# Sharing constants and row buffers between the six stages of a decoder kernel, and moving waits and loads across their boundaries

## The chip, the cores and the metric

The kernel runs on one core of a Trainium2 chip. The time is the device time of one execution of the whole program in microseconds (us). Three executions of the kernel before took 2789.03, 2781.17 and 2781.28 us; their median, 2781.28, is the time before. One more execution was recorded by the profiler.

## What is computed

A decoder works on x of shape 16 x 256 x 256 (batch, rows, width) with a context of the same shape, in float32. Six sublayers follow one another, each as `x = layernorm(x + f(x))`:

```python
x = _layernorm(x + _L0_attn_ref(x, ...))                     # differential causal self attention
x = _layernorm(x + _L0_xattn_ref(x, ctx_1024, ctx_1024, ...))  # cross attention, 16 heads
x = _layernorm(x + _L0_ffn_ref(x, ...))                      # mixture of experts
x = _layernorm(x + _L1_attn_ref(x, ...))                     # state space layer
x = _layernorm(x + _L1_xattn_ref(x, ctx_1024, ctx_1024, ...))  # causal cross attention
x = _layernorm(x + _L1_ffn_ref(x, ...))                      # feed forward with low-rank parts
```

The self attention has 32 query heads of width 16 on 8 key heads; two softmaxes per output head are subtracted, the second times a lambda made of `exp(sum(lambda_q1 * lambda_k1)) - exp(sum(lambda_q2 * lambda_k2))`. The cross attentions project queries from x and keys and values from the context; the second has a causal mask and biases on queries, keys and values. The mixture of experts sends each row to 2 of 8 gated experts by the sigmoid of a router's logits, beside a shared expert. The state space layer is a convolution, a scan over the rows and a gated norm. The last sublayer sums two weighted feed forward experts that share their large weights.

## The kernel before

The six sublayers are six stages of one program: self, cross, moee, ssm, causal and ffn (`decoder`, L3481 to L3501). A stage allocates its tiles in SBUF (names begin with the stage's), and then runs one block, in which each engine has its own stream of instructions and waits on semaphores for the others. TensorE (PE) multiplies, VectorE (DVE), ScalarE (ACT) and GpSimd (POOL) do the elementwise work, SyncE (SP) issues most transfers. Between stages x stands in HBM (`mid`, 16 batches of 256 x 256); only from cross to moee is it kept in SBUF (`kept_x`). Batches pass through a software pipeline: `Step` and `batches` say which batch an engine is at, with the first and last batches peeled off.

Every float32 product is made of three (L79 to L81): an operand is split into a rounded part `_hi` and the rest `_lo`, by a cast and a subtraction, on whichever engine the code names.

The end of a stage: SP waits for the stage's last stores (for cross and causal L380); then a barrier over all engines, a block in which GpSimd clears the stage's semaphores (`Memory.clear_semaphores`, L110 to L121), and another barrier. A stage's weights can be loaded while the stage before it runs, into two places that outlast the stages, `ahead_front` and `ahead_back` (the functions `*_ahead`, passed in as `ahead`).

The start of the self stage: SP issues the lambdas, the weights (128x1536 float32, 768 KB), the output weights, four constants (`ident`, `identb`, `mask`, `ones`), the next stage's weights and then the first x rows (128x2x256, 256 KB; L959 to L971). VectorE makes w_hi and w_lo of the weights (L1346, L1348), then the lambda, the output weights' two parts and the fill of `v_pad`, and only then the first x_lo (L1417). The weights, and later the output weights, pass through the tile `self_probs`, which is why rows on weights show that name. TensorE turns the first x rows (L1044) and projects. GpSimd fills key and query tiles (L1441), waiting for each fill before the next.

The start of cross and causal (`cross_attention`): SP issues the first context rows `c_t` (256 KB), the first x rows, the four constants again, the bias `bvo`, for causal also the bias columns `bqk` (L317 to L325), then the loads ahead, and, when GpSimd's fills are done, the second batch (L329, L330). VectorE makes w_hi and w_lo of all four weights at once (L666, L668; 128x2048) and fills `v_pad` (L670). GpSimd splits the first context (`split_context`, L754 and L756), then fills the eight parts of `stacks` (L763) and goes on to the lower half of the keys (`k_split`, L804). TensorE and ScalarE wait for all constants at their start:

```python
pe.wait_ge(consts_loaded, CONSTS * 16)
pe.wait_ge(w_hi_ready, 1)
pe.wait_ge(w_lo_ready, 1)
```

The start of moee (`expert_tiles`): SP loads ident, router, bias and a table (L1700); TensorE turns the kept rows (`scan`, L1730), ScalarE first splits the shared expert's weights (L1842, L1844) and then keeps the turned rows (L1833). At its end rows are gathered and scattered by transfers that GpSimd issues; ssm (`state_space`) loads nine constants and the shared rows (L2286 to L2291). In ffn, `FeedForwardInputs` (L3058) was loaded during causal, with an ident of its own; `RowNorm` (L124) holds the output tile.

The places named in the rows: `cross_misc` is the bank of TensorE's accumulators in which transposes and projections land, `cross_q_full` and the like are what is kept of them.

## Time and profile before

| what | us |
|---|---|
| median of three executions | 2781.28 |
| the profiled execution | 2787.02 |
| its span | 2784.9 |
| start of self, cross, moee, ssm, causal, ffn in the span | 0, 738.0, 1129.6, 1692.6, 2155.9, 2536.0 |
| TensorE's matmuls, busy | 2455.1 (88% of the span) |
| VectorE, busy | 1921.6 (69%) |
| GpSimd, busy | 1564.4 (56%) |
| ScalarE, busy | 1434.1 (51%) |

The span runs from the first to the last record of the profiled execution, whose own time is 2.1 us more. The starts of the stages are the first instructions behind the barriers, read from the timeline. Shares are means over stages that differ: TensorE is busy 339.8 of cross's 391.6 us, and 367.3 of ssm's 463.3.

### The profile page before, as it was taken

The page shows a single profiled execution, that of the slowest core. Times are in us where ns is not written, and L with a number is a line of the kernel's source. Part 1 is how long each engine was busy: PE and PEld are TensorE (multiplying, and loading weights), DVE is VectorE, ACT ScalarE, POOL GpSimd, SP SyncE. Part 2 cuts the span into 40 slices and gives each one's busy share as a digit, 9 for nine tenths or more (in the row PEclk, how much of TensorE's full clock was granted, in tenths as well). Part 3 has the DMA queues.
Part 4 walks back from the last instruction along what each step waited for, and adds up shares of the span by engine and source line. Part 5 has one row for each costly group of instructions (what it writes and reads, how often), then busy time and mean ns, then how long its engine had stood idle before and what let it go on. Part 6 is the DMA issues. An engine that isn't in the chain of part 4 may idle for free. (4 is left out here: it accounts for less than half of the span.)

```text
span 2784.9 us, 66303 instructions
## 1 busy us (share of the span) xinstructions
PE 2455.1 (88%) x24760; PEld 2025.6 (73%) x24760; DVE 1921.6 (69%) x3087; ACT 1434.1 (51%) x2247; POOL 1564.4 (56%) x1871
## 2 busy tenths in 40 slices
PE   4899999999599998798999994888896799996998
PEld 3677666676466665798999993677775577775998
DVE  2566666677358877263888885999985377775776
ACT  2566555565246665333665663656663356553333
POOL 3565665666334553036666664777764577763443
PEclk8899999999789999799999997999997799998999
DMA  7555555552377784124666663111100877751111
GB/s 180 130 146 130 141 142 127 142 147 68 93 202 202 196 207 103 36 73 148 215 229 220 230 218 116 46 31 46 31 12 21 231 209 202 214 146 35 57 56 49
DMA packets 229623, 364.07 MB, mean 131 GB/s; under 512 B 53536, under 2 KB 158752, under 8 KB 221856
## 3 DMA queue, kind: packets, MB, share of 16 engines
q1 hardware_dynamic: 208832, 281.87, 37.7%
q0 software_dynamic: 17376, 78.13, 8.0%
q8 instruction: 153, 2.51, 0.4%
q10 hardware_dynamic: 3200, 1.05, 0.2%
q14 instruction: 62, 0.51, 0.1%
HBM read 232.27 MB, written 133.69 MB: 131 GB/s over the span
## 5 line engine op out<-in xcount | busy, mean ns | idle before, releaser
L1243 ACT ACTIVATE self_probs<-self_score_ps 128x768 f32<-128x768 f32 x256 | 207.4, 810 | 217.7 <-PE self_score_ps L1145 214.4
L1451 POOL TENSOR_SCALAR_AFFINE_SELECT self_probs<-self_probs 128x512 f32<-128x512 f32 x256 | 167.2, 654 | 217.7 <-ACT self_probs L1243 215.1
L1372 DVE TENSOR_REDUCE self_neg_max<-self_max_ps 128x2 f32<-128x256 f32 x256 | 108.0, 422 | 227.6 <-PE self_max_ps L1131 224.5
L685 DVE TENSOR_REDUCE cross_neg_max<-cross_max_ps 128x4 f32<-128x1024 f32 x128 | 156.0, 1222 | 73.1 <-PE cross_max_ps L473 71.2
L601 ACT ACTIVATE cross_probs<-cross_score_ps 128x1024 f32<-128x1024 f32 x128 | 131.0, 1024 | 93.3 <-PE cross_score_ps L495 93.0
L1373 DVE TENSOR_REDUCE self_neg_max<-self_max_ps 128x2 f32<-128x512 f32 x256 | 174.2, 680 | 0.0
L2160 POOL TENSOR_TENSOR moee_h_lo<-moee_h,moee_h_hi 128x512 fp32r<-128x512 f32 x78 | 112.0, 1436 | 92.0 <-ACT moee_h_hi L1897 91.2
L3458 POOL TENSOR_TENSOR ffn_g_lo<-ffn_g_full,ffn_g_hi 128x512 fp32r<-128x512 f32 x64 | 82.2, 1284 | 129.0 <-ACT ffn_g_hi L3344 116.6
L1145 PE MATMUL self_score_ps<-self_q_stack,self_k_stack 49*128 49x128 f32 (+1 forms) x1024 | 131.6, 336 | 23.9 <-issue 10.2
L1897 ACT ACTIVATE moee_h_hi<-moee_h 128x512 fp32r<-128x512 f32 x110 | 69.5, 632 | 160.9 <-DVE moee_h L2063 160.9
L601 ACT ACTIVATE causal_probs<-causal_score_ps 128x768 f32<-128x768 f32 x128 | 103.8, 811 | 92.1 <-PE causal_score_ps L495 92.0
L79 PE MATMUL moee_g_ps<-moee_x_hi,moee_in_hi 128*128 128x256 f32 x440 | 132.1, 300 | 9.7 <-DVE moee_x_lo L2050 5.5
L1145 PEld LDWEIGHTS self_score_ps<-self_q_stack,self_k_stack 49*128 49x128 f32 x1024 | 79.1, 191 | 73.0 <-issue 40.1
L1125 PE MATMUL self_max_ps<-self_k_stack,self_q_stack 48*128 48x128 f32 (+1 forms) x1024 | 108.7, 292 | 26.4 <-POOL self_k_stack L1482 25.5
L2063 DVE TENSOR_TENSOR moee_h<-moee_u_ps,moee_silu 128x512 f32<-128x512 f32 x110 | 75.5, 686 | 80.9 <-PE moee_u_ps L81 76.5
L2103 POOL DMA_INDIRECT x_tiles<-kept_x,moek_slot x64 | 65.2, 1019 | 109.7 <-issue 104.9
L80 PE MATMUL moee_g_ps<-moee_x_lo,moee_in_hi 128*128 128x256 f32 x440 | 126.5, 287 | 0.0
L81 PE MATMUL moee_g_ps<-moee_x_hi,moee_in_lo 128*128 128x256 f32 x440 | 126.5, 287 | 0.0
L775 POOL TENSOR_SCALAR_AFFINE_SELECT causal_probs<-causal_probs 128x512 f32<-128x512 f32 x128 | 85.6, 669 | 71.8 <-ACT causal_probs L601 68.0
L79 PE MATMUL moee_y_ps<-moee_out_hi,moee_h_hi 128*128 128x256 f32 x440 | 125.2, 284 | 0.7 <-DVE moee_out_lo L2015 0.7
L79 PE MATMUL moee_u_ps<-moee_x_hi,moee_in_hi 128*128 128x256 f32 x440 | 125.5, 285 | 0.0
L81 PE MATMUL moee_u_ps<-moee_x_hi,moee_in_lo 128*128 128x256 f32 x440 | 125.0, 284 | 0.0
(488 smaller groups left out, 9659.9 us busy)
## 6 DMA issues: line engine op xcount, KB each, us to landing
self_q<-self_q_split SPq DMA_DIRECT2D x48, 512.0 KB, 3.2
self_q_raw<-self_q SPq DMA_DIRECT2D x32, 768.0 KB, 7.4
cross_stacks<-cross_qk SPq DMA_DIRECT2D x64, 384.0 KB
causal_stacks<-causal_qk SPq DMA_DIRECT2D x64, 384.0 KB
moe_y_tiles<-moee_y SPq DMA_DIRECT2D x55, 256.0 KB, 2.4
x_tiles<-zeros SPq DMA_DIRECT2D x16, 624.0 KB, 4.5
moee_xT<-x_tiles SPq DMA_DIRECT2D x39, 256.0 KB, 7.2
cross_qk<-cross_k_split SPq DMA_DIRECT2D x16, 512.0 KB, 3.9
```

Source lines behind the costliest of these rows:

```text
L79: pe.matmul(out, a[0], b[0], start=start, stop=False, **kw)
L80: pe.matmul(out, a[0], b[1], start=False, stop=False, **kw)
L81: return pe.matmul(out, a[1], b[0], start=False, stop=stop, **kw)
L601: nc.scalar.activation(probs[i // 2][:, a, :, lo:], score_ps[:, :, lo:], ACT.Exp, scale=HD ** -0.5).then_inc(prob_ready, 1)
L685: last = dve.tensor_reduce(neg_max[p][:, tile, :, col % 4, :], bank[:].rearrange("p a (q k) -> p a q k", q=QT), AX.X, ALU.max, negate=True)
L1125: last = pe.matmul(max_ps[i % 2][:, ab, q * S:q * S + (q + 1) * P], q_stack[rows, 4 * tile + c, q * P:(q + 1) * P], k_stack[p][rows, tile, ...
L1145: last = pe.matmul(score_ps[:, ab, j * S + k * P:(j + 1) * S], k_stack[p][rows, tile, k * P:(k + 1) * P], q_stack[rows, 4 * tile + c, k * P:],
L1243: nc.scalar.activation(probs[g % 4][:, a, :, P:], score_ps[:, :, P:], ACT.Exp, scale=HD ** -0.5).then_inc(prob_ready, 1)
L1372: dve.tensor_reduce(neg_max[:, tile, :, c, 0:1], bank[:, :, 0:P], AX.X, ALU.max, negate=True)
L1373: dve.tensor_reduce(neg_max[:, tile, :, c, 1:2], bank[:, :, S:2 * S], AX.X, ALU.max, negate=True).then_inc(max_kept, 1)
L1451: pool.affine_select(diagonal, diagonal, [[0, 2], [0, 2], [1, P]], ALU.is_ge, zero, base=0, channel_multiplier=-1).then_inc(prob_masked, 1)
L2160: pool.tensor_tensor(h_lo[p][f][:].rearrange("p j s -> p (j s)"), h[f][:], h_hi[p][f][:].bitcast(F32).rearrange("p j s -> p (j s)"), ALU.s ...
```

## The change

A new class `Lasting` holds what several stages use: the four constants, loaded once in the self stage, the two output tiles `y_out` and, for each stage, the semaphores that count its stores. No stage waits for its own stores at its end any more. The wait stands in the next stage: in cross and causal on SP behind the first two loads, in moee at SP's head and on TensorE, in ssm at SP's head, in ffn on SP behind its first load.

The first context of cross and causal, and causal's bias columns, are loaded a stage ahead behind the weights, into `ahead_front` and `ahead_back`. moee's table, router and bias are loaded during cross. At the start of cross and causal ScalarE makes the first c_hi and then the w_hi of queries, values and outputs; VectorE makes the keys' w_hi, c_lo and the keys' w_lo, and then the other three w_lo. GpSimd begins with its fills. TensorE waits for the keys' weights before the first key projection and for the others before the first query projection. The context of every second batch is then loaded over the first one, in `ahead_front` or `ahead_back`.

In the self stage the first x rows are issued ahead of the constants, VectorE's w_hi waits for the weights alone, the first x_lo (`lower_x`) stands right behind w_lo, and TensorE waits for the split weights behind its first transposes. The query tiles are filled in parts, and GpSimd waits for its fills once, behind the last.

What VectorE executes at the start of the program shows the last of these. L1346 and L1348 make w_hi and w_lo, L1357 to L1362 are on the output weights, L1417 is x_lo. Before:

```order
L1346 CAST self_w_hi<-self_probs 128x1536 [waits self_consts_loaded]
L1348 TENSOR_TENSOR self_w_lo<-self_probs,self_w_hi 128x1536 [waits self_w_hi_ready]
L1350 TENSOR_TENSOR self_lam<-self_lam_exp 128x1 [waits self_lam_exp_ready]
L1352 TENSOR_SCALAR self_lam<-self_lam 128x1 [waits self_lam_step]
L1354 SCALAR_TENSOR_TENSOR self_coef<-self_parts,self_lam 128x1 [waits self_lam_step]
L1357 TENSOR_SCALAR self_probs<-self_probs,self_coef 128x1024 [waits self_lam_step]
L1360 CAST self_wo_hi<-self_probs 128x1536 [waits self_coef_ready]
L1362 TENSOR_TENSOR self_wo_lo<-self_probs,self_wo_hi 128x1536 [waits self_w_hi_ready]
L1364 MEMSET self_v_pad 128x1024 x2
L1417 TENSOR_TENSOR self_x_lo<-self_misc,self_x_hi 128x512 [waits self_xhi_ready] x2
```

And in the changed kernel (line numbers are its own):

```order
L1381 CAST self_w_hi<-self_probs 128x1536 [waits self_w_loaded]
L1383 TENSOR_TENSOR self_w_lo<-self_probs,self_w_hi 128x1536 [waits self_w_hi_ready]
L1387 TENSOR_TENSOR self_x_lo<-self_misc,self_x_hi 128x512 [waits self_xhi_ready]
L1393 TENSOR_TENSOR self_lam<-self_lam_exp 128x1 [waits self_lam_exp_ready,self_consts_loaded]
L1395 TENSOR_SCALAR self_lam<-self_lam 128x1 [waits self_lam_step]
L1397 SCALAR_TENSOR_TENSOR self_coef<-self_parts,self_lam 128x1 [waits self_lam_step]
L1400 TENSOR_SCALAR self_probs<-self_probs,self_coef 128x1024 [waits self_lam_step]
L1403 CAST self_wo_hi<-self_probs 128x1536 [waits self_coef_ready]
L1405 TENSOR_TENSOR self_wo_lo<-self_probs,self_wo_hi 128x1536 [waits self_w_hi_ready]
L1407 MEMSET self_v_pad 128x1024 x2
```

The first x_lo passed the lambda, the output weights and the fill of `v_pad`, and the wait for the constants moved from w_hi to the lambda.

On SP, from the end of self into cross, the last stores go out with `mid<-self_y_out`, `L848` is the end of the block, and the loads of cross follow. Before:

```order
L1015 DMA mid<-self_y_out 128x2x256 [waits self_out_ready] x2
L848 UNCONDITIONAL_BRANCH [waits self_stored1,self_stored0]
L315 UNCONDITIONAL_BRANCH [waits barrier_Pool_Activation_PE_DVE_SP_release]
L317 DMA cross_c_t<-ctx_t 128x2x256
L318 DMA cross_x_tok<-mid 128x2x256
L319 DMA cross_ident<-ident 128x128
L320 DMA cross_identb<-identb 128x128
L321 DMA cross_mask<-mask 128x256
L322 DMA cross_ones<-ones 128x64
L323 DMA cross_bvo<-cross_b 128x512
L1547 DMA ahead_back<-experts_in 128x2048
L1548 DMA ahead_back<-experts_out 128x1024
```

And in the changed kernel:

```order
L1051 DMA mid<-lasting_y_out 128x2x256 [waits self_out_ready] x2
L889 UNCONDITIONAL_BRANCH
L347 UNCONDITIONAL_BRANCH [waits barrier_Pool_Activation_PE_DVE_SP_release]
L349 DMA cross_x_tok<-mid 128x2x256
L350 DMA cross_bvo<-cross_b 128x512
L1592 DMA ahead_back<-experts_in 128x2048 [waits lasting_stored_self_1,lasting_stored_self_0]
L1593 DMA ahead_back<-experts_out 128x1024
L1597 DMA kept_table<-moe_tables 128x512
L1597 DMA kept_router<-router 128x16
L1597 DMA kept_router_bias<-router_bias 128x8
L355 DMA cross_x_tok<-mid 128x2x256 [waits cross_zeroed]
```

The wait for the stores moved from the end of the block to behind two loads of the next; five loads are gone there, and three of the stage after it have come.

On VectorE at the start of cross, `ahead_front` holds the four weights (128x2048) and, in the changed kernel, the first context. Before:

```order
L666 CAST cross_w_hi<-ahead_front 128x2048 [waits ahead_cross_there]
L668 TENSOR_TENSOR cross_w_lo<-ahead_front,cross_w_hi 128x2048 [waits cross_w_hi_ready]
L670 MEMSET cross_v_pad 128x1024 x2
L733 TENSOR_TENSOR cross_x_lo<-cross_misc,cross_x_hi 128x512 [waits cross_xhi_ready,cross_consts_loaded,cross_v_zeroed]
L733 TENSOR_TENSOR cross_x_lo<-cross_misc,cross_x_hi 128x512 [waits cross_xhi_ready]
```

And in the changed kernel:

```order
L698 CAST cross_w_hi<-ahead_front 128x512 [waits ahead_cross_there]
L700 TENSOR_TENSOR cross_c_lo<-ahead_front,cross_c_hi 128x512 [waits cross_chi_ready]
L702 TENSOR_TENSOR cross_w_lo<-ahead_front,cross_w_hi 128x512 [waits cross_k_hi_ready]
L705 TENSOR_TENSOR cross_w_lo<-ahead_front,cross_w_hi 128x512 [waits cross_w_hi_ready]
L705 TENSOR_TENSOR cross_w_lo<-ahead_front,cross_w_hi 128x512 x2
L708 MEMSET cross_v_pad 128x1024 x2
L770 TENSOR_TENSOR cross_x_lo<-cross_misc,cross_x_hi 128x512 [waits cross_xhi_ready,cross_v_zeroed]
```

The cast and the subtraction over four weights became one over the keys' weights each, with c_lo, which GpSimd made before, between them.

The diff, cut to its core. The removed wait for stored semaphores at the end of a block, shown once, goes in self, cross, moee, ssm and causal alike.

```diff
+class Lasting:
+        m = Memory(nc, stack, "lasting")
+        self.y_out = [m.sb(f"y_out{i}", [P, QT, D]) for i in range(2)]
+        self.stored = {stage: m.sems(f"stored_{stage}_") for stage in ("self", "cross", "moee", "ssm", "causal")}
+        self.tables_there = m.sem("tables_there")
+    def load_constants(self, sp, loaded):
+        sp.dma_start(self.identb[:], self.a["identb"]).then_inc(loaded, 16)
+        sp.dma_start(self.mask[:], self.a["mask"]).then_inc(loaded, 16)
+        sp.dma_start(self.ones[:], self.a["ones"]).then_inc(loaded, 16)
+    def wait_stored(self, eng, stage, count=B):
+        for p in range(2):
+            eng.wait_ge(self.stored[stage][p], (count + 1 - p) // 2 * 16)
...
-            sp.dma_start(c_t[0][:], c_rows[0]).then_inc(c_loaded[0], 16)
             sp.dma_start(x_tok[0][:], x_rows[0]).then_inc(x_loaded[0], 16)
-            sp.dma_start(ident[:], consts["ident"]).then_inc(consts_loaded, 16)
-            sp.dma_start(identb[:], consts["identb"]).then_inc(consts_loaded, 16)
-            sp.dma_start(mask[:], consts["mask"]).then_inc(consts_loaded, 16)
-            sp.dma_start(ones[:], consts["ones"]).then_inc(consts_loaded, 16)
-            sp.dma_start(bvo[:], biases.partition_broadcast(P)).then_inc(consts_loaded, 16)
-            if has_qkv_bias:
-                sp.dma_start(bqk[:], bias_cols).then_inc(consts_loaded, 16)
+            sp.dma_start(bvo[:], biases.partition_broadcast(P)).then_inc(bvo_loaded, 16)
+            lasting.wait_stored(sp, before)
...
             run(sp, body)
-            for p in range(2):
-                sp.wait_ge(stored[p], B // 2 * 16)
...
-            pe.wait_ge(consts_loaded, CONSTS * 16)
-            pe.wait_ge(w_hi_ready, 1)
-            pe.wait_ge(w_lo_ready, 1)
...
                 pe.wait_ge(xhi_ready, st.done(3))
                 pe.wait_ge(xlo_ready, st.done(3))
+                if not st.has(2):
+                    pe.wait_ge(w_hi_ready, 1)
+                    pe.wait_ge(w_lo_ready, 1)
...
+                if not st.has(2):
+                    pe.wait_ge(k_hi_ready, 1)
+                    pe.wait_ge(k_lo_ready, 1)
...
-            act.wait_ge(consts_loaded, CONSTS * 16)
+            act.wait_ge(there, AHEAD * 16)
+            nc.scalar.activation(c_hi[0][:], c_t[0], ACT.Identity).then_inc(chi_ready, 1)
+            for i in (0, 2, 3):
+                last = nc.scalar.activation(w_hi[:, i], w_all[:, i], ACT.Identity)
+            last.then_inc(w_hi_ready, 1)
...
-            dve.wait_ge(w_there, 16)
-            dve.tensor_copy(w_hi[:], w_all).then_inc(w_hi_ready, 1)
+            dve.wait_ge(there, AHEAD * 16)
+            dve.tensor_copy(w_hi[:, 1], w_all[:, 1]).then_inc(k_hi_ready, 1)
+            dve.wait_ge(chi_ready, 1)
+            dve.tensor_tensor(c_lo[0][:], c_t[0], c_hi[0][:].bitcast(F32), ALU.subtract).then_inc(clo_ready, 1)
+            dve.wait_ge(k_hi_ready, 1)
+            dve.tensor_tensor(w_lo[:, 1], w_all[:, 1], w_hi[:, 1].bitcast(F32), ALU.subtract).then_inc(k_lo_ready, 1)
             dve.wait_ge(w_hi_ready, 1)
-            dve.tensor_tensor(w_lo[:], w_all, w_hi[:].bitcast(F32), ALU.subtract).then_inc(w_lo_ready, 1)
+            for i in (0, 2, 3):
+                last = dve.tensor_tensor(w_lo[:, i], w_all[:, i], w_hi[:, i].bitcast(F32), ALU.subtract)
+            last.then_inc(w_lo_ready, 1)
             for t in range(2):
                 dve.memset(v_pad[t][:], 0.0).then_inc(v_zeroed, 1)
             dve.wait_ge(v_zeroed, 2)
-            dve.wait_ge(consts_loaded, CONSTS * 16)
...
-                pool.wait_ge(c_loaded[p], (st.nth(3) + 1) * 16)
+                if st.parity(3) == 0:
+                    pool.wait_ge(c_loaded[p], st.nth(3) * 16)
+                else:
+                    pool.wait_ge(c_loaded[p], (st.nth(3) + 1) * 16)
...
-            split_context(Step(0, -3))
...
-            sp.dma_start(w_all, weights).then_inc(consts_loaded, 16)
+            sp.dma_start(w_all, weights).then_inc(w_loaded, 16)
+            sp.dma_start(x_tok[0][:], x_rows[0]).then_inc(x_loaded[0], 16)
+            sp.dma_start(ident[:], lasting.a["ident"]).then_inc(consts_loaded, 16)
             sp.dma_start(wo_all, w_out).then_inc(consts_loaded, 16)
-            sp.dma_start(ident[:], consts["ident"]).then_inc(consts_loaded, 16)
-            sp.dma_start(identb[:], consts["identb"]).then_inc(consts_loaded, 16)
-            sp.dma_start(mask[:], consts["mask"]).then_inc(consts_loaded, 16)
-            sp.dma_start(ones[:], consts["ones"]).then_inc(consts_loaded, 16)
+            lasting.load_constants(sp, consts_loaded)
             ahead(sp)
...
-            load(Step(0, -3), 3)
...
-            pe.wait_ge(consts_loaded, 6 * 16)
-            pe.wait_ge(w_hi_ready, 1)
-            pe.wait_ge(w_lo_ready, 1)
+            pe.wait_ge(consts_loaded, 5 * 16)
...
+                if not st.has(2):
+                    pe.wait_ge(w_hi_ready, 1)
+                    pe.wait_ge(w_lo_ready, 1)
...
-            dve.wait_ge(consts_loaded, 6 * 16)
+            dve.wait_ge(w_loaded, 16)
             dve.tensor_copy(w_hi[:], w_all).then_inc(w_hi_ready, 1)
             dve.wait_ge(w_hi_ready, 1)
             dve.tensor_tensor(w_lo[:], w_all, w_hi[:].bitcast(F32), ALU.subtract).then_inc(w_lo_ready, 1)
+            def lower_x(st):
+                dve.wait_ge(xhi_ready, st.done(3))
+                dve.tensor_tensor(x_lo[:].rearrange("p k s -> p (k s)"), misc[:],
+                                  x_hi[:].bitcast(F32).rearrange("p k s -> p (k s)"), ALU.subtract).then_inc(xlo_ready, 1)
+            lower_x(Step(0, -3))
+            dve.wait_ge(consts_loaded, 5 * 16)
...
-            fills = [(raw[:].bitcast(F32), 1.0) for raw in k_raw + q_raw] + [(neg_half[:], -0.5)]
-            for n, (what, value) in enumerate(fills):
-                pool.memset(what, value).then_inc(zeroed, 1)
-                pool.wait_ge(zeroed, n + 1)
+            pool.memset(neg_half[:], -0.5).then_inc(zeroed, 1)
+            for raw in k_raw:
+                pool.memset(raw[:].bitcast(F32), 1.0).then_inc(zeroed, 1)
+            for raw in q_raw:
+                for g in range(PARTS):
+                    pool.memset(raw[:, g * JQ // PARTS:(g + 1) * JQ // PARTS, :].bitcast(F32), 1.0).then_inc(zeroed, 1)
+            pool.wait_ge(zeroed, FILLS)
...
+        table, router, bias = routing
+        for dst, src in ((table[:], a["moe_tables"]), (router[:], a["router"]),
+                         (bias[:], a["router_bias"].partition_broadcast(P))):
+            sp.dma_start(dst, src).then_inc(lasting.tables_there, 16)
...
         sp.dma_start(attention_weights(back), a["cross1_w"]).then_inc(causal_there, 16)
+        sp.dma_start(first_context(back), context).then_inc(causal_there, 16)
+        sp.dma_start(bias_columns(back), a["cross1_cols"]).then_inc(causal_there, 16)
...
-            for dst, src in ((ident[:], consts["ident"]), (rw[:], router), (bias[:], router_bias.partition_broadcast(P)),
-                             (table[:], tables)):
-                sp.dma_start(dst, src).then_inc(loaded, 16)
+            lasting.wait_stored(sp, "cross")
             ahead(sp)
...
-            pe.wait_ge(loaded, 4 * 16)
+            pe.wait_ge(lasting.tables_there, 3 * 16)
+            lasting.wait_stored(pe, "cross")
...
+            lasting.wait_stored(sp, "moee", ALL_TILES)
             sp.dma_start(y_shared[0][:], y_rows[0]).then_inc(sh_loaded[0], 16)
-            for dst, src in ((ident[:], consts["ident"]), (triang[:], tri), (cw[:], conv_w), (cb[:], conv_b),
+            for dst, src in ((triang[:], tri), (cw[:], conv_w), (cb[:], conv_b),
                              (nw[:], norm_w), (dcol[:], d_cols), (wo_in, w_out)):
...
             sp.dma_start(x_tok[0][:], x_rows[0]).then_inc(x_loaded[0], 16)
+            lasting.wait_stored(sp, "causal")
...
             sp.dma_start(attention_weights(front[:]), a["cross0_w"]).then_inc(cross_there, 16)
+            sp.dma_start(first_context(front[:]), context).then_inc(cross_there, 16)
```

## Rows read from the trace of the kernel before

**Rows 1.** Timeline of TensorE, 0 to 25 us: start us, us, engine line op out<-in [idle before <-releaser].

```profile
12.78 1.09 PE L1044 MATMUL self_misc<-self_ident,self_x_tok 128*128 128x128 f32 x4 [12.78 <-DVE self_w_lo L1348]
19.45 0.55 PE L79 MATMUL self_misc<-self_x_hi,self_w_hi 128*128 128x256 f32 x1 [5.58 <-DVE self_x_lo L1417]
```

**Rows 2.** Timelines of VectorE, GpSimd and SyncE, 0 to 25 us.

```profile
9.51 1.22 DVE L1346 CAST self_w_hi<-self_probs 128x1536 fp32r<-128x1536 f32 x1 [4.47 <-DMA self_ones<-ones]
10.76 1.76 DVE L1348 TENSOR_TENSOR self_w_lo<-self_probs,self_w_hi 128x1536 fp32r<-128x1536 f32 x1
...
13.86 0.96 DVE L1360 CAST self_wo_hi<-self_probs 128x1536 fp32r<-128x1536 f32 x1
...
18.68 0.63 DVE L1417 TENSOR_TENSOR self_x_lo<-self_misc,self_x_hi 128x512 fp32r<-128x512 f32 x1
...
9.97 0.79 POOL L1441 MEMSET self_neg_half<- 128x2 f32 x1
...
1.74 0.43 SPq L961 DMA_DIRECT2D self_probs<-self_w  x1
```

**Rows 3.** Transfers issued at 0 to 14 us: queue, count, KB, median us to landing.

```profile
self_probs<-self_w SPq DMA_DIRECT2D x1, 768.0 KB, 4.8
...
self_parts<-coef_parts SPq DMA_DIRECT2D x1, 1.0 KB, 2.9
```

**Rows 4.** Timelines around the end of self (SPq: SyncE's queue).

```profile
734.69 0.38 SPq L1015 DMA_DIRECT2D mid<-self_y_out  x1
...
738.00 0.38 SPq L317 DMA_DIRECT2D cross_c_t<-ctx_t  x1
...
743.38 7.17 POOL L763 MEMSET cross_stacks<- 128x1024 f32 x8
...
746.06 0.58 PE L79 MATMUL cross_misc<-cross_c_hi,cross_w_hi 128*128 128x256 f32 x1 [15.49 <-DMA cross_bvo<-cross_b]
...
750.58 0.38 SPq L329 DMA_DIRECT2D cross_x_tok<-mid  x1
...
758.00 0.61 POOL L754 CAST cross_c_hi<-cross_c_t 128x512 fp32r<-128x512 f32 x1
```

**Rows 5.** By source line, SyncE's last waits: durations ns, first to last start us.

```profile
L848 SPq COMPARE_BRANCH  x1: 38/38/38, 736.9 to 736.9; - x1
...
L380 SPq EVENT_SEMAPHORE  x1: 17/17/17, 1128.5 to 1128.5; - x1
...
L380 SPq EVENT_SEMAPHORE  x1: 17/17/17, 2534.4 to 2534.4; - x1
```

**Rows 6.** Timeline of ScalarE at the start of moee.

```profile
1129.64 2.00 ACT L1842 ACTIVATE moee_in_hi<-ahead_back 128x1024 fp32r<-128x1024 f32 x2 [3.45 <-PEq L111]
1131.55 1.04 ACT L1844 ACTIVATE moee_out_hi<-ahead_back 128x1024 fp32r<-128x1024 f32 x1
...
1135.69 0.60 ACT L1833 ACTIVATE moee_xT<-moee_xT_ps 128x512 f32<-128x512 f32 x1 [3.10 <-PE moee_xT_ps L1730]
```

**Rows 7.** By source line, drains at the ends of moee and ssm.

```profile
L1580 POOLq DRAIN  x1: 7932/7932/7932, 1683.9 to 1683.9; - x1
...
L1580 SPq DRAIN  x1: 7/7/7, 1690.7 to 1690.7; - x1
...
L2186 POOLq DRAIN  x1: 5537/5537/5537, 2149.4 to 2149.4; - x1
...
L2186 SPq DRAIN  x1: 7/7/7, 2153.1 to 2153.1; - x1
```

**Rows 8.** Timelines at the start and the end of causal.

```profile
2155.92 0.38 SPq L317 DMA_DIRECT2D causal_c_t<-ctx_t  x1
...
2162.59 0.58 PE L79 MATMUL causal_misc<-causal_c_hi,causal_w_hi 128*128 128x256 f32 x1 [16.70 <-DMA causal_bqk<-cross_cols]
...
2532.31 0.38 SPq L370 DMA_DIRECT2D mid<-causal_y_out  x1
```

**Rows 9.** By tile, the first product of cross's key projections: ns, first to last start.

```profile
L79 PE MATMUL cross_misc<-cross_c_hi,cross_w_hi x64: 277/281/582, 746.1 to 1047.0; 128*128 128x256 f32 x64
```

138 lines of the change are left out of this document (66 added, 72 removed).

## The prediction

> **What bounds the kernel now.** The page comes first: TensorE is the busiest engine, over the whole span. But a change of this kind is not to be read from totals: the six stages stand one behind the other, and between two of them nothing runs. The timelines of the ends and beginnings show what a start waits for; the view by source line shows the sequencers' own instructions (drains, branches) at an end; the chain of waits covers only the last stage and helps little.
>
> At the program's start TensorE transposes the first rows at 12.78 and projects from 19.45 [rows 1]. The transposes wait for VectorE's w_lo (10.76 + 1.76), VectorE for the last of the constants (9.51), and x_lo, which the projection needs, stands on VectorE behind the output weights until 18.68 [rows 2].
>
> At the end of the first stage SP issues the last store at 734.69, for 0.38 us; its wait for that store ends at 736.9, and the next stage's first instruction starts at 738.00 [rows 4, 5]. There TensorE starts at 746.06, 8.06 us into the stage, released by the last constant [rows 4]. The fifth stage begins the same way: 2155.92, TensorE at 2162.59 [rows 8]. In the third, TensorE waits for the tables, while ScalarE begins at 1129.64 and makes the first kept tile at 1135.69 [rows 6].
>
> One boundary differs from the next in who is last. At the ends of the third and fourth stages GpSimd's drain lasts 7.93 and 5.54 us, until 1691.8 and 2154.9, while SP has waited out its stores and drained by 1690.7 and 2153.1 [rows 7].
>
> **The change part by part.** The sum is made against the profiled execution, 2787.0 us, which is 5.7 above the median, 2781.3. A gain is how much earlier the first dependent work of a stage starts; all after it moves along, since its loops are untouched.
>
> Program start. One more transfer, x_tok (256 KB), is ahead of the constants. 768 KB landed 4.8 us after issue, 1 KB 2.9 us [rows 3]; a third of the difference is 0.63, so the constants are there at 9.51 + 0.63 = 10.14 (bounds: nothing and 1.6, a third of the whole 4.8). TensorE no longer waits for the split weights there: transposes 1.09 [rows 1], ScalarE 0.60 (the same 128x512 form in [rows 6]), VectorE's x_lo 0.63, and 0.14 to TensorE as at 19.31 to 19.45 [rows 1, 2]: 12.60 instead of 19.45. The weights do not limit: they land at 1.74 + 4.8 = 6.54, a cast of 0.96 that may wait 0.9 for a fill, and 1.76 for w_lo end by 10.2 [rows 2, 3, 4]. The output weights follow later and are needed only by the first output. Gain **6.8** (5.9 to 7.5).
>
> First to second stage. SP does not wait for its last store: 736.9 less the issue's end at 735.07 is 1.8. That store is awaited by SP after two loads of the next stage and has landed by then. Inside the stage, weights and the first context are there. ScalarE makes c_hi (0.60) beside VectorE's key cast; then VectorE does c_lo and the keys' w_lo (0.63 each), with hand-overs of 0.14: TensorE at 2.1. But GpSimd now fills from the first moment, 8 fills in 7.17 us, 0.90 each [rows 4]. In the first stage a cast of 128x1536 took 1.22 while GpSimd filled and 0.96 while it did not, and the 128x2 fill behind it took 0.79 [rows 2]: one waits for the other. So I let the key cast wait one fill: 0.90 + 0.32 + 0.63 + 0.63 + 0.14 = 2.6. The start falls from 8.06 to 2.6, **5.45** (5.95 if nothing waits; 3.65 if all three VectorE instructions wait a fill). With the store **7.25**.
>
> The rule behind that row, in the Trainium skill, "SBUF — State Buffer", section "Who interferes with whom": VectorE's copies and casts in their two-port mode and GpSimd exclude each other for a whole instruction, whoever begins first, while a subtraction with two SBUF inputs is held up only by a GpSimd instruction that reads SBUF, which a fill does not. The trace agrees on the cast (1.22 against 0.96) and shows no subtraction beside a fill. By the rule the start is at 2.6; without it 2.1, and the sum 1.1 larger over the two stages.
>
> What is later there, and covered: the fills end some 7.5 us into the stage and SP's next loads, the bias and k_split's lower half stand behind them. The x rows of the second batch were issued at 750.58, 4.5 us after TensorE's start, with the context behind them, and will be 4.9 after it; GpSimd's split of that context, behind q_split, came at 758.00, 12 after it [rows 4]. Were that cover gone, a few tenths would show. The loads ahead (tables, router) ride behind x_tok and the bias; 1.5 MB of expert weights were there before.
>
> Second to third stage. Tables are loaded a stage ahead. TensorE itself awaits the stores of the kept rows, which land at 1128.5 [rows 5], so its transposes can end by 1129.7. But ScalarE first splits the shared weights until 1132.59, 2.95 after its start at 1129.64 [rows 6]. With the stage 1.8 earlier, that is 1130.8 instead of 1135.69 for the first kept tile. Gain **4.85** (4 if a wake-up costs more; not above, since ScalarE's work does not shrink).
>
> Third to fourth stage. The barrier waits for GpSimd's drain, not for SP [rows 7], so the removed wait is worth nothing: **0** (up to 1.7 if the drain itself follows the stores). One load fewer at the start and two more behind it are taken as nothing.
>
> Fourth to fifth. Again the drain: the stage begins where it did. Inside, 6.67 becomes 2.6 as in the second stage: **4.05** (bounds as there, and up to 1.8 more if the drain follows the stores).
>
> Fifth to sixth. SP's wait ends at 2534.4, its issue at 2532.69 [rows 5, 8]: **1.7**. The last stage's own wait stands behind its first load.
>
> Shared buffers and constants save no time beyond these loads. Sum: 6.8 + 7.25 + 4.85 + 0 + 4.05 + 1.7 = 24.65; 2787.0 becomes 2762.4, and on the median 2781.3 - 24.6 = **2756.7 us**.
>
> **The rivals.** *The drains follow the stores.* GpSimd's long drains occur only in the two stages in which it issues transfers itself, and end 1.1 and 1.8 us after SP's [rows 7]; should they track the stores, two boundaries give 1.7 and 1.8 more: 2753.2. Against it: the two differences are unequal, and the drains begin when GpSimd is through.
>
> *The first ramp is given back.* The first scores need rows sent through HBM and back; if these transfers, not the projections, set their start, the 6.8 are lost: 2763.5. For it speaks that 1.25 MB for the second stage now queue among them; against, that they were issued long before.
>
> *Every VectorE instruction waits for a fill* at both attention starts: 3.65 instead of 5.45, twice 1.8: 2760.3.
>
> *The ramps are all given back* because the second batch waits for loads that stand behind the fills: 6.8 + 5.45 + 4.05 = 16.3 go, and with the tables' loads late for the third stage 4.85 more, so 3.5 remain: 2777.8, no change that can be told. The loads' distance above speaks against it.
>
> *Slower.* The three attention loops could settle in another rhythm after a different start. The second stage's projections begin at 746.1 and end their run at 1047.0 over 15 periods, 20 us each [rows 9]. If each of the 48 batches loses 0.51 us, the gain is gone; at 0.69 the kernel is 8.3 slower, 2789.6. Nothing in the loops' code changes, and what ends their waits is TensorE and ScalarE, not the start.
>
> **How the numbers follow.** A measurement of this kernel can tell about 0.3% (8.3 us) from no change. Chances: my forecast 0.63; drains follow 0.12; first ramp given back 0.10; harsher fills 0.07; all given back 0.05; slower 0.03. The first four are faster: 0.92, 0.05 the same, 0.03 slower. The bounds of the terms reach 5.2 below and 5.4 above the forecast (2751.5 to 2762.1); with the second and third cases, and a microsecond or two for the runs' spread, 2750 to 2766.
>
> **What would show it.** Right: TensorE's first projection near 12.6; next stage's first SP instruction about 1.5 us after the last store's issue begins at the first, second and fifth boundaries, and unchanged after GpSimd's drain at the third and fourth; projections 2.1 to 2.6 us into both cross stages; the first kept tile about 3 us into the third. Wrong: a drain of GpSimd that ends earlier relative to its last work, a key product that starts later than 3 us, or the first exponential of a stage less early than its projections. If the loops' periods differ, the whole sum falls.

## The result and the profile after

The changed kernel takes **2766.98 us** (median of 4 executions, 2765.72 to 2768.09). Beside it, on the same chip, the kernel before took 2783.8 (4 executions, 2781.17 to 2789.03): a ratio of 0.9937, interval 0.9922 to 0.9951. So it is faster, as forecast, by 16.8 us where 24.65 were forecast, and 1 us outside the range (2750 to 2766).

| | before | after |
|---|---|---|
| the profiled execution, us | 2787.02 | 2768.09 |
| its span | 2784.9 | 2765.9 |
| first projection of self | 19.45 | 12.99 |
| first instruction of cross | 738.00 | 729.50 |
| first key product of cross | 746.06 | 733.00 |
| first kept tile of moee | 1135.69 | 1115.18 |
| first transfer of causal | 2155.92 | 2138.99 |
| first key product of causal | 2162.59 | 2141.60 |
| start of ffn | 2536.0 | 2516.92 |

The table by stage of the kernel after, cut at the first instruction of each stage (length us, busy us of each engine, granted clock, DMA share, GB/s):

```profile
0.00:729.50 729.50, 651.03 (x8032) 476.50 (x8032) 457.27 (x812) 394.03 (x594) 419.27 (x543) 0.95 0.55 130
729.50:1112.32 382.82, 334.12 (x3936) 240.97 (x3936) 270.80 (x344) 219.08 (x324) 173.32 (x248) 0.94 0.71 182
1112.32:1675.30 562.98, 531.38 (x4312) 526.02 (x4312) 393.55 (x428) 285.39 (x418) 303.95 (x302) 0.97 0.48 171
1675.30:2138.99 463.69, 367.64 (x2448) 308.28 (x2448) 384.85 (x701) 249.44 (x393) 311.91 (x322) 0.89 0.14 42
2138.99:2516.92 377.93, 338.00 (x4192) 253.58 (x4192) 246.24 (x472) 199.74 (x356) 254.00 (x375) 0.94 0.72 187
2516.92:2765.90 248.98, 229.25 (x1840) 219.81 (x1840) 175.95 (x338) 91.28 (x171) 98.27 (x85) 0.97 0.17 51
```

Before, the lengths were 738.0, 391.6, 563.0, 463.3, 380.1 and 248.9, at granted clocks of 0.94, 0.91, 0.96, 0.89, 0.93 and 0.98. The clock is no lower now than it was, but for 0.01 in the last stage, whose length did not change. The surprise stands in the third and fifth rows. moee makes its first kept tile 2.9 instead of 6.1 us into the stage, 3.2 sooner, and is as long as before; causal starts 2.6 instead of 6.67 into the stage, a head start of 4, ends 1.9 sooner behind its last work, and is only 2.2 shorter.

Followed from work to work, the starts gave what was summed, but for one: 6.46 at the first projection, 1.8 for the store of self, 4.56 (not 5.45) inside the start of cross, 4.8 from the last work of cross to moee's first kept tile, nothing at the two drains, 4.06 at causal, 1.9 at ffn: 23.6 of 24.65. Between these points the loops, whose code is the same, gave and took: cross from the first key product to the last exponential 2.6 shorter, moee from the first kept tile to the last copy **3.1 longer**, causal, counted as cross, **3.8 longer**; with a few tenths elsewhere that is 4.6 lost, and 19.0 left. The medians differ by 2.1 less, since the profiled execution of before stood 3.2 above the median of its 4 and that of after 1.1.

The start of the program as it is now, TensorE and then VectorE:

```profile
10.37 1.12 PE L1076 MATMUL self_misc<-lasting_ident,self_x_tok 128*128 128x128 f32 x4 [10.37 <-DMA lasting_ones<-ones]
12.99 0.55 PE L79 MATMUL self_misc<-self_x_hi,self_w_hi 128*128 128x256 f32 x1 [1.50 <-DVE self_x_lo L1387]
```

```profile
6.75 1.19 DVE L1381 CAST self_w_hi<-self_probs 128x1536 fp32r<-128x1536 f32 x1 [1.60 <-DMA self_probs<-self_w]
7.97 1.76 DVE L1383 TENSOR_TENSOR self_w_lo<-self_probs,self_w_hi 128x1536 fp32r<-128x1536 f32 x1
...
12.16 0.69 DVE L1387 TENSOR_TENSOR self_x_lo<-self_misc,self_x_hi 128x512 fp32r<-128x512 f32 x1 [2.42 <-ACT self_x_hi L1340]
...
729.55 2.11 DVE L698 CAST cross_w_hi<-ahead_front 128x512 fp32r<-128x512 f32 x1 [2.68 <-PEq L111]
731.58 0.67 DVE L700 TENSOR_TENSOR cross_c_lo<-ahead_front,cross_c_hi 128x512 fp32r<-128x512 f32 x1
732.17 0.68 DVE L702 TENSOR_TENSOR cross_w_lo<-ahead_front,cross_w_hi 128x512 fp32r<-128x512 f32 x1
```

These rows answer to [rows 1, 2] and, at cross, to [rows 4]: w_lo is ready at 9.7, before the transposes, and the last constant (at 10.37, forecast 10.14) sets the start. The last three rows are the start of cross, 0.05 us behind the barrier. The cast of the keys' weights lasts 2.11, where 0.32 of work and one fill of 0.90 were assumed.

The drains at the end of moee and of ssm, which answer to [rows 7]:

```profile
L1633 POOLq DRAIN  x1: 7936/7936/7936, 1666.5 to 1666.5; - x1
...
L1633 SPq DRAIN  x1: 122/122/122, 1671.5 to 1671.5; - x1
...
L2232 POOLq DRAIN  x1: 5536/5536/5536, 2132.5 to 2132.5; - x1
...
L2232 SPq DRAIN  x1: 123/123/123, 2134.3 to 2134.3; - x1
```

SP is now through 2.8 and 3.6 ahead of GpSimd's drain instead of 1.1 and 1.8, and the drains have kept their 7.94 and 5.54. The removed waits bought nothing there, as the sum had it.

### The profile page after: what moved, and what is told of

Same layout as the page of the kernel before. It is cut to its first block and busy times, and to the rows that moved or that the text cites. A ratio compares the mean times of both kernels' runs of the same rounds, so it can differ in the third digit from the quotient of the medians.

```text
span 2765.9 us, 66315 instructions
## 1 busy us (share of the span) xinstructions
PE 2451.4 (89%) x24760; PEld 2025.2 (73%) x24760; DVE 1928.7 (70%) x3095; ACT 1439.0 (52%) x2255; POOL 1560.7 (56%) x1873
```

## The experiments

Three questions were left: whether the start of the program keeps its gain, why the cast took 2.11, and why moee and causal ran longer. Where several kernels share a chip, the kernel before ran beside them; its medians there were 2784.8, 2786.7, 2784.8 and 2786.4 (18, 13, 9 and 11 executions). The three executions that the forecast started from were on the low side.

Stretches of the profiled executions in us, from the first to the last work of a stage's loop (causal and cross: first key product to last exponential; moee: first kept tile to last copy; self: first projection to last output), and the place of causal's first `stacks` tile in SBUF, its address modulo 512 bytes:

| kernel | self | cross | moee | causal | place |
|---|---|---|---|---|---|
| before | 714.7 | 362.8 | 552.0 | 352.0 | 0 |
| before_again | 714.8 | 361.7 | 551.6 | 351.3 | 0 |
| self_start | 715.2 | 360.0 | 554.6 | 351.5 | 0 |
| before_causal_at_32 | 715.3 | 362.9 | 552.1 | 353.0 | 32 |
| before_causal_at_256 | 717.0 | 359.9 | 550.7 | 352.1 | 256 |
| after | 714.4 | 360.2 | 555.1 | 355.8 | 480 |
| after_again | 713.3 | 360.8 | 554.9 | 355.2 | 480 |
| own_context | 706.6 | 362.2 | 559.3 | 355.7 | 480 |
| fills_behind_cast | 713.5 | 360.6 | 552.5 | 355.1 | 480 |
| moee_shift | 711.6 | 361.9 | 556.0 | 357.1 | 480 |
| all_at_64 | 705.1 | 363.1 | 556.1 | 355.6 | 64 |
| causal_at_64 | 715.4 | 362.4 | 556.2 | 352.8 | 0 |
| places_and_cast | 710.2 | 358.1 | 555.0 | 353.3 | 0 |
| all_three | 715.2 | 357.1 | 550.0 | 351.8 | 0 |

self differs by up to 12 us between executions, moee by 2.6 in its first three tiles alone (34.7 to 37.3) and again where it passes to the routed ones; a single total proves little. All but the ratios below come from one profiled execution of each kernel. The experiments are read from the stretch that each of them aims at. By "routed tiles" the steady part of moee is meant, from the 16th to the last of VectorE's 55 copies of `moee_y_ps`. The expectations call its length 357.3 and 360.0; both were miscounted by 2.8, and 354.5 and 357.2 are meant. The difference of 2.7 stands.

### The two kernels again

before_again is the kernel before and after_again the kernel after, without an edit.

> The kernel before, unchanged, profiled a second time. Four stretches serve as rulers: cross from its first key product to its last exponential (746.06 to 1108.9, 362.8 us; changed kernel 360.2), moee from its first kept tile to its last copy of y (1135.69 to 1687.70, 552.0; changed 555.1), causal from its first key product to its last exponential (2162.59 to 2514.6, 352.0; changed 356), ssm from its first load to its last output (457.6; changed 457.9). If what these stretches gained and lost belongs to the change, they come out within 0.5 us of the values of before. If it is the luck of one execution, at least two of them move by 1 us or more, most of all cross, whose 362.8 is the long one.

> The changed kernel, unchanged, for a second profile and a tighter ratio. If the losses belong to the change: moee 555 and causal 356 again, and about 2767 us, 0.993 to 0.995 of before. If they are the luck of one execution: moee between 552 and 555 and causal between 352 and 356, and the ratio still holds since it is a median of many.

before_again: 2789.52 (one execution). after_again: 2769.17 (6 executions, 2762.42 to 2777.26), ratio 0.9943 (0.9920 to 0.9965). moee's routed tiles (354.5 and 354.6 before, 357.2 and 357.3 after) and causal (352.0 and 351.3, 355.8 and 355.2) repeat, each kernel with its own. cross does not: it took 1.1 less in before_again, more than the 0.5 that was allowed for. What did not repeat is the cast at the start of cross. VectorE and GpSimd of after_again there:

```profile
728.67 7.45 DVE L698 CAST cross_w_hi<-ahead_front 128x512 fp32r<-128x512 f32 x1 [2.68 <-PEq L111]
736.04 0.67 DVE L700 TENSOR_TENSOR cross_c_lo<-ahead_front,cross_c_hi 128x512 fp32r<-128x512 f32 x1
```

```profile
728.67 7.17 POOL L803 MEMSET cross_stacks<- 128x1024 f32 x8
```

Here the cast waited for all eight fills, 7.45 us. The key product came at 737.46, 8.8 us into the stage, as late as in kernels with the old start, which take 7.9 to 8.8 there (8.06 in before). So the cost of this start differs between executions of the same program.

### The start of the program alone

self_start is the kernel before with the edits of the self stage's start and nothing else:

```diff
-            sp.dma_start(w_all, weights).then_inc(consts_loaded, 16)
+            sp.dma_start(w_all, weights).then_inc(w_loaded, 16)
+            sp.dma_start(x_tok[0][:], x_rows[0]).then_inc(x_loaded[0], 16)
...
-            dve.wait_ge(consts_loaded, 6 * 16)
+            dve.wait_ge(w_loaded, 16)
...
+            lower_x(Step(0, -3))
+            dve.wait_ge(consts_loaded, 5 * 16)
```

> The kernel before with the edits at the start of the self stage alone. The sum of the prediction gives 6.8 us, the profile of the changed kernel 6.5 at the first projection and 6.7 at the last output of self, so 2774 to 2776 against 2781 if everything behind moves along. If the loops settle by the offset at which they begin, the moee or causal stretch changes by 1 to 4 us here too, though no code of theirs is touched, and the gain at the end lies anywhere between 2 and 9. If they depend on the tiles' places, moee stays at 552.0 and causal at 352.0.

2778.18 (10 executions, 2773.12 to 2784.77) beside 2784.76 (18): 6.6 less, ratio 0.9975 (0.9961 to 0.9988). TensorE's first projection:

```profile
13.15 0.55 PE L79 MATMUL self_misc<-self_x_hi,self_w_hi 128*128 128x256 f32 x1 [1.77 <-DVE self_x_lo L1354]
```

6.3 sooner than [rows 1], and the stretch behind it as long as before. The start keeps its gain; the rival "the first ramp is given back" falls. moee's routed tiles (354.6) and causal (351.5) take what they took before, so what cost there came with the other parts. moee as a whole, the ruler named ahead, did change, to 554.6 from 552.0, but in its tiles before the routed ones, where kernels scatter without an edit.

### The context where it was

Is causal slower because every second context now lies in `ahead_back`? own_context gives the attention stages two tiles of their own again; only the first context is read from the place ahead:

```diff
-        c_t = [first_context(place_ahead), m.sb("c_t1", [P, KT, S])[:]]
+        c_first = first_context(place_ahead)
+        c_t = [m.sb(f"c_t{i}", [P, KT, S])[:] for i in range(2)]
```

> The changed kernel, but only the first context is read from the place ahead; the contexts of later batches are loaded into a tile of the stage's own, as before. If the causal loop lost its 4 us because every second context lands in the place that outlasts the stages, causal falls from 356 to 352 and the kernel gains 4 us. If the loss has to do with the offset or with the execution, causal stays between 354 and 357 or moves without a rule.

2766.57 (5 executions, 2764.99 to 2773.46), 0.9939 (0.9917 to 0.9960); causal 355.7. The context's place is not it. The cast at cross took 1.23 in this execution, one fill, as it does at causal in the kernel after:

```profile
2139.03 1.23 DVE L698 CAST causal_w_hi<-ahead_back 128x512 fp32r<-128x512 f32 x1 [8.08 <-PEq L111]
```

### Where causal's tiles lie

With the constants and bias columns gone, the tiles behind them begin at other addresses. Three kernels move them by small unused tiles. causal_at_64 is the kernel after with a tile of 32 bytes that brings causal's large tiles to multiples of 64, in fact of 512; before_causal_at_32 takes them away from there in the kernel before; all_at_64 rounds the size of every tile in the stages but ssm up to 64 bytes.

```diff
+        if causal:
+            m.sb("pad", [P, 8])
```

> The changed kernel with 32 unused bytes per partition behind the causal stage's bias tile. In the kernel before nearly all tiles of causal lie at multiples of 64 bytes; in the changed kernel the 16 bytes of the bias columns are gone from the stage (32 with their filling), and all tiles lie 32 bytes off. If it is the place: causal from its first key product to its last exponential 351 to 352.5 instead of 355 to 356, TensorE's wait there for the row of the maxima 0.5 us or less instead of 2 to 3, and the kernel 3.5 to 4.5 us faster than the changed one. If the loop is slow because it starts earlier after its stage's start: 355 to 356 as before.

> The counterpart: the kernel before, with 32 unused bytes behind the bias columns in causal, so that its tiles lie 32 bytes off a multiple of 64, and nothing else. If it is the place: causal 355 to 356 instead of 351.3 to 352.0, and the kernel some 4 us slower than before. If it is the earlier start: 351 to 352.

> The changed kernel with every tile of self, cross, moee, causal and ffn at a multiple of 64 bytes; in the kernel before self, cross and moee lie 32 bytes off as they do in the changed one. If the place matters wherever the loop waits for its transfers: causal 351 to 352.5, cross 356 to 358 instead of 360.2 to 362.2, self up to 8 us less than its 713 to 714 (its transfers take a smaller share, 0.55 against 0.77, so the gain may be nothing), moee unchanged at 552 to 559. If the place matters in causal alone, cross and self stay.

causal_at_64: 2763.94 (4 executions, 2757.58 to 2770.47), ratio 0.9914 (0.9883 to 0.9946), causal 352.8, 3.0 less than after. before_causal_at_32: 2787.56 (10), 0.9999 (0.9983 to 1.0015), causal 353.0, some 1.0 to 1.7 above the three executions with the tiles at 0, and no difference that the total can tell. That is neither of the two outcomes written down for it (355 to 356, or 351 to 352): in the kernel before, the place costs about 1 us, not 4. all_at_64: 2761.82 (4), 0.9910 (0.9888 to 0.9932), but causal 355.6: at 64 there is nothing to be had, and the theory of 64 bytes falls. In its profiled execution self took 705.1, 9 less than in after; whether self gains from its places is open, since own_context, with self untouched, had 706.6.

That left 512 bytes, or 256. before_causal_at_256 is the kernel before with a tile of 256 bytes in causal.

```diff
+        if causal:
+            m.sb("pad", [P, 64])
```

> The kernel before with 256 unused bytes behind the bias columns in causal. So far causal took from its 4th to its 16th batch 243.3 to 244.1 us in the four kernels whose tiles there begin at a multiple of 512 bytes, and 245.1 to 247.1 in the six where they lie 32, 64 or 480 bytes off, whatever else they had. If 512 is the measure: 245 to 247 here. If 64 or 256 is the measure and the kernel with all tiles at 64 was slow for something else: 243 to 244.

2786.05 (one execution), causal 352.1, as at 0. So 512 most likely falls too, as far as one execution each can tell: 32 took 353.0. From the 4th to the 16th batch (counted between ScalarE's `causal_q_split`), places 0 and 256 give 242.5 to 244.3 us in seven executions, places 32, 64 and 480 give 245.1 to 247.5 in seven. 256 bytes fit all of them; 128 would too, and was not tried.

The transfers in the middle of causal show the likely way, ten batches of before and then of after (queue: packets, MB, share of 16 engines; the windows are 203.78 and 205.79 us):

```profile
q1 hardware_dynamic: 23131, 41.41, 75.0%
```

```profile
q1 hardware_dynamic: 23082, 41.24, 76.5%
```

That is 0.75 x 16 x 203.78 / 41.41 = 59.1 us of an engine for a megabyte before, and 61.1 after. Over the same ten batches places 0 and 256 have 59.1 to 60.2 in all seven, the others 59.8 to 61.1: the ranges overlap, since all_at_64, slow as it is, has 59.8 and places_and_cast 60.2. TensorE's waits in the same two windows:

```profile
PE causal_score_ps L495 <- DMA causal_stacks<-causal_max_row: 0.5, 2, 0.3
```

```profile
PE causal_score_ps L522 <- DMA causal_stacks<-causal_max_row: 2.2, 6, 0.6
```

The scores wait longer for the row of maxima that comes back by a transfer. In before_causal_at_32 too it is 2.4, beside 0.5 or less in the four other kernels with the old stages. But causal_at_64 still had 1.8 us of it in five waits and was 3 us faster, so this wait is at most a part of the price; how dearer transfers become 2 or 3 us in twelve batches is not settled. The Trainium skill, "DMA: Bandwidth & Descriptors", section "How a descriptor splits into AXI transactions", says that a descriptor that does not start at a multiple of 256 bytes starts its first transaction at the boundary below, and that the unused bytes are paid for. The places agree with it, and so does the sign of the 59.1 against 61.1; no run here shows the transactions themselves.

### The fills behind the cast

fills_behind_cast lets GpSimd wait for the keys' cast before it fills; nothing else:

```diff
+            pool.wait_ge(k_hi_ready, 1)
```

> The changed kernel, with GpSimd waiting for the cast of the keys' weights before its fills at the start of cross and causal. In three profiles that cast waited for one, two or all eight fills (2.6, 3.5 and 8.9 us from the start of the stage's first transfer to the first key product). If the fills are the cause and the order decides: 2.0 to 2.4 us in both stages, the cast 0.32 to 0.40. If something else holds the cast up (the context, the code), the scatter stays. The kernel gains 0.5 to 5 us, by which case the changed kernel had.

2764.87 (4 executions, 2761.07 to 2770.95), 0.9929 (0.9902 to 0.9957). VectorE and TensorE at the start of cross:

```profile
728.65 0.43 DVE L698 CAST cross_w_hi<-ahead_front 128x512 fp32r<-128x512 f32 x1 [2.68 <-PEq L111]
729.29 0.69 DVE L700 TENSOR_TENSOR cross_c_lo<-ahead_front,cross_c_hi 128x512 fp32r<-128x512 f32 x1 [0.21 <-ACT cross_c_hi L584]
```

```profile
730.73 0.55 PE L79 MATMUL cross_misc<-cross_c_hi,cross_w_hi 128*128 128x256 f32 x1 [7.73 <-DVE cross_w_lo L702]
```

The cast takes 0.43 and the key product comes 2.1 us into the stage, in causal too (2134.76 to 2136.89): the time that the prediction gave for "nothing waits". The cause is shown. It is worth 0.5 at causal and 0.5, 1.4 or 6.7 at cross, depending on how many fills went first; the median, 2.1 below that of after, can't tell that apart from the spread.

### The pattern of the routed tiles

In all five profiles of kernels with the old stages the routed copies come 9.78 and 8.98 us apart in turn, and the steady part takes 354.5 to 354.6 us. In the seven profiles with the new stages and no shift of VectorE's stream they come 9.70 and 9.10 apart, with a stumble at the first (10.0 and 9.9) and one of 10.4 at the 23rd, 9.81 and 8.96 behind that, and it takes 356.9 to 357.3. The first and last of these copies on VectorE, before and then after:

```profile
1333.21 0.68 DVE L2071 TENSOR_TENSOR moee_y<-moee_y_ps,kept_x 128x512 f32<-128x512 f32 x1
...
1687.70 0.69 DVE L2074 COPY moee_y<-moee_y_ps 128x512 f32<-128x512 f32 x1 [2.80 <-PE moee_y_ps L81]
```

```profile
1313.10 0.68 DVE L2117 TENSOR_TENSOR lasting_y_out<-moee_y_ps,kept_x 128x512 f32<-128x512 f32 x1
...
1322.50 0.69 DVE L2109 TENSOR_TENSOR moee_h<-moee_u_ps,moee_silu 128x512 f32<-128x512 f32 x1 [0.19 <-issue]
...
1324.92 3.00 DVE L2056 TENSOR_TENSOR moee_in_lo<-ahead_back,moee_in_hi 128x1024 fp32r<-128x1024 f32 x1 [1.13 <-ACT moee_in_hi L1908]
...
1670.33 0.69 DVE L2120 COPY lasting_y_out<-moee_y_ps 128x512 f32<-128x512 f32 x1 [2.79 <-PE moee_y_ps L81]
```

354.49 against 357.23. Where they part, at the first routed tile, VectorE of after pauses 0.19 for nothing that the profile shows, and its next split (in_lo) takes 3.00. When in_lo begins, GpSimd is issuing an indirect transfer (`DMA_INDIRECT`, rows gathered by an index), and its h_lo follows 0.60 behind in_lo:

```profile
1324.56 0.94 POOL L2194 DMA_INDIRECT ahead_back<-experts_out,moee_row  x1 [0.30 <-issue]
1325.52 1.30 POOL L2206 TENSOR_TENSOR moee_h_lo<-moee_h,moee_h_hi 128x512 fp32r<-128x512 f32 x1
```

Before, there is no pause, h_lo begins 0.88 behind in_lo, and it is h_lo that is held up, to 1.51. First VectorE, then GpSimd:

```profile
1344.75 1.23 DVE L2010 TENSOR_TENSOR moee_in_lo<-ahead_back,moee_in_hi 128x1024 fp32r<-128x1024 f32 x1 [1.13 <-ACT moee_in_hi L1862]
```

```profile
1344.67 0.94 POOL L2148 DMA_INDIRECT ahead_back<-experts_out,moee_row  x1 [0.30 <-issue]
1345.63 1.51 POOL L2160 TENSOR_TENSOR moee_h_lo<-moee_h,moee_h_hi 128x512 fp32r<-128x512 f32 x1
```

So in_lo began 0.08 us into GpSimd's indirect transfer before, and ran at once; it began 0.36 us into it after, and ended only behind the transfer and h_lo. The other tiles of both kernels agree: an in_lo that begins up to 0.20 us into this transfer takes 1.23, one that begins 0.33 to 0.57 into it takes 2.79 to 3.03, and in the steady pattern the two take turns. Whether the transfer or the h_lo behind it holds VectorE is not shown: an in_lo 0.44 us into the other indirect transfer of a tile, with no h_lo behind it, took 1.22. The pause, found in all seven profiles with the longer length and in none of the others, moves the first in_lo from one case to the other.

A guess was that the pause depends on where in VectorE's stream moee begins: by the traces VectorE executes 1663 instructions before its first of moee in the new stages, 1658 or 1659 in the old. moee_shift adds to the kernel after waits on a semaphore that is long there, at the end of cross; 119 of them become 59 instructions, which puts moee 64 behind its old position.

```diff
             run(dve, body)
+            if not causal:
+                for _ in range(119):
+                    dve.wait_ge(there, AHEAD * 16)
```

> The changed kernel with 59 more instructions on VectorE (waits that are long fulfilled) behind its last work in cross; the code of moee then stands 64 instructions behind where it stood in the kernel before, and nothing else of moee changes. In all four kernels with the old code moee's routed tiles come in the pattern 9.78, 8.98 us, in all six with the new code 9.70, 9.10 with a stumble of 1 us at two places; it begins at the first routed tile, where VectorE pauses 0.19 us with nothing to wait for and its subtraction then lets GpSimd's go first. If that pause comes from where the instructions lie: 9.78, 8.98 again, and moee from its 16th to its last copy of y 2.7 us shorter (357.3 us instead of 360.0). If it comes from the tiles' places or from what the engines share: 9.70, 9.10 again.

2772.19 (one execution). The waits themselves cost 4.1 us between cross and moee (26.1 instead of 22.0), but behind them the old pattern is back:

```profile
1328.00 0.68 DVE L2112 TENSOR_TENSOR moee_h<-moee_u_ps,moee_silu 128x512 f32<-128x512 f32 x1
...
1330.40 1.23 DVE L2059 TENSOR_TENSOR moee_in_lo<-ahead_back,moee_in_hi 128x1024 fp32r<-128x1024 f32 x1 [1.13 <-ACT moee_in_hi L1911]
```

No pause, 1.23, and 354.58 from the 16th copy to the last. That 59 more instructions ahead of moee take the 2.7 us away is shown; that it is their number and not something else about them, and what the pause is, is not: no other number was tried.

### A version that beats both

places_and_cast is the kernel after with the fills behind the cast and cross's and causal's tiles at multiples of 512:

```diff
+        m.sb("pad", [P, 8 if causal else 56])
...
+            pool.wait_ge(k_hi_ready, 1)
```

> The changed kernel with the fills behind the keys' cast, and the large tiles of cross and causal at multiples of 512 bytes (224 and 32 unused bytes). By the theory of the places causal takes 243 to 244 from its 4th to its 16th batch instead of 246 to 247, and cross, which lay 224 to 320 bytes off in all kernels so far, 244 to 246 instead of 247.2 to 249.4; the key products start 2.1 us into both stages. Together 6 to 10 us less than the changed kernel: 2757 to 2762 in the mean of its runs. If the places don't matter in cross: 2760 to 2764.

2759.03 (5 executions, 2755.36 to 2761.82), 0.9908 (0.9891 to 0.9924). cross 358.1, less than in any kernel so far, causal 353.3, as at the other places at 0; moee still 555.0. cross is a second test of the places, and its outcome was foretold. In the twelve kernels above this row of the table its large tiles lie at no multiple of 256 bytes, and from its 4th to its 16th batch it took 246.2 to 249.4 us (247.9 in fills_behind_cast, which differs by the places alone). Here it took 245.9, and in the next kernel 244.9.

all_three adds the 119 waits, now in the self stage, behind the fills of `v_pad`, where VectorE has time:

```diff
+            for _ in range(119):
+                dve.wait_ge(w_loaded, 16)
```

> The changed kernel with all three mends: the fills behind the keys' cast, the large tiles of cross and causal at multiples of 512 bytes, and 59 more instructions on VectorE, now behind its fills at the start of self, where it stood idle for 8.4 us. By the three findings: key products 2.1 us into both stages, causal 243 to 244.5 us from its 4th to its 16th batch, and moee in the pattern 9.78, 8.98 with 357.3 us from its 16th to its last copy. That is 2.7 us less than the kernel with the first two mends, 2754 to 2758, and 26 to 31 less than before. If the pattern in moee hangs on more than where VectorE's instructions lie, 9.70, 9.10 and 2757 to 2761.

**2753.27 us** (6 executions, 2751.12 to 2764.03) beside 2786.41 (11): ratio 0.9888 (0.9865 to 0.9911), 33 us less than the kernel before. Its profiled span, 2751.9, is 14.0 below that of after: 1.9 at the two starts, 3.1 in cross, 5.1 in moee (2.7 of it in the routed tiles; 2.5 in the first three, which vary as much with no edit), 4.0 in causal; the rest of the program is within a microsecond. TensorE's wait for the row of maxima in ten batches of its causal:

```profile
PE causal_score_ps L523 <- DMA causal_stacks<-causal_max_row: 0.2, 1, 0.2
```

The last step, from places_and_cast to all_three, lies inside the two intervals; that its routed tiles take 354.53 is read from the trace.

## Why the prediction was right and wrong

**Program start: right.** 6.8 forecast, 6.46 in the profile, 6.6 in the medians of the part alone. The constants land at 10.37 (10.14 forecast).

**First to second stage: the store right, the start wrong in one term.** SP's next stage begins 1.48 us behind the beginning of the last store's issue, as forecast. "So I let the key cast wait one fill" is the step that failed. The cast lost to one fill (four of the profiles with the change in it), two (after) or eight (after_again), and the upper bound, one fill for each of three instructions (4.4 us into the stage), was below the worst case, 8.8. In the profile of after the start came 3.5 us into the stage instead of 2.6, beyond the 3 us that the prediction had named as a sign of being wrong, and cost 0.9 of the sum; fills_behind_cast shows that the fills are the cause. (The 1.1 given for one fill at both stages is 1.0 by the prediction's own terms.) The two subtractions did not wait (0.67 and 0.68 beside the fills), so the rival in which each of them waits was wrong as a mechanism. The Trainium skill, "SBUF — State Buffer", section "Who interferes with whom", says that a cast and GpSimd's instruction exclude each other for a whole instruction; the rows agree, but I had counted one instruction, and of eight fills in a row without a gap one, two or all eight went ahead of the cast.

**Second to third, third to fourth, fourth to fifth, fifth to sixth: right.** 4.8 of 4.85 at moee; 0 at the two drains; 4.06 of 4.05 at causal, where the cast lost to one fill; 1.9 of 1.7 at ffn. The rival "the drains follow the stores" falls by its own sign: the drains kept their length and their distance from GpSimd's last work (2.99 us at moee, 0.04 at ssm). "All given back" falls too: the starts gave 23.6 us.

**"All after it moves along, since its loops are untouched": wrong, and the main error.** The prediction put this term at nothing because no code of the loops changes, and named differing periods as what would bring the sum down. It cost 3.1 in moee and 3.8 in causal, and gave 2.6 in cross, which other executions of the old code gave as well (359.9 to 362.9) and which is no effect of the change that can be told. In moee 2.7 come with the pause that 59 more instructions on VectorE take away. In causal about 3 go with the places of its tiles in the changed kernel, though in the kernel before the same kind of move cost only about 1. About 1 more goes in the first three batches (48.9 to 49.6 us from the first `causal_q_split` to the fourth in all nine kernels with the new stages, 48.0 to 48.2 in the old); that it is part of the head start given back is not shown.

**"Shared buffers and constants save no time beyond these loads": wrong with the other sign.** In causal they cost time: taking tiles away moved those behind them, from place 0 to 480.

**The slower rival** had the right kind of mechanism, a loop that settles in another rhythm, with too few places and too large a price: 0.24 us for each batch of causal where it needed 0.51, and moee, which it did not name.

**The base.** The forecast was set on 2781.3, three executions; later series gave 2784.8 to 2786.7. That worked against it: from 2784.8 the same sum would have given 2760.1, 3.4 nearer to what was measured. The gain itself, 16.8 us for 24.65, does not depend on it.

## What to carry to other kernels

A gain at the start of a stage is kept only if the loop behind it stays in step, so after an edit that removes tiles or instructions, compare the periods of every loop whose code did not change, before and after. Where buffers are taken away, look at what address the big transfers' tiles now have, and try a small unused tile. And don't start a row of fills on GpSimd beside a cast on VectorE that everything waits for: one wait cost nothing that shows here and took the scatter out.

## What the runs showed of the hardware

- A cast of 128x512 beside a row of back-to-back fills lasted 1.23, 2.11 or 7.45 us, and 0.43 without them. Which it was changed from execution to execution of the same program at cross (2.11 and 7.45), while at causal it was 1.23 in both. In the four other kernels whose fills begin with the cast it was 1.23 at both stages.
- In moee a subtraction of 128x1024 with two operands in SBUF on VectorE that began up to 0.20 us into GpSimd's 0.94 us for an indirect transfer took 1.23, and at the first routed tile GpSimd's subtraction behind the transfer then took 1.51 instead of 1.30. One that began 0.33 to 0.57 into it took 2.79 to 3.03 and ended behind both. Which of the two held it is not shown. A quarter of a microsecond turned over who waits, and with it the pattern of 39 tiles.
- Fifty-nine instructions without work, put at the end of the stage ahead (moee_shift) or two stages ahead (all_three), took away a pause of 0.19 us on VectorE in moee.
- With causal's large tiles at multiples of 256 bytes the transfers of ten batches took 59.1 to 60.2 us of an engine for a megabyte, at other places 59.8 to 61.1, and causal's batches 4 to 16 took 242.5 to 244.3 us against 245.1 to 247.5. In cross the same batches took 244.9 and 245.9 against 246.2 to 249.4.
